# A scan that projects its tiles 0.75 steps apart in place of 0.84, with the first choice of rows, the mean rows and the last shifts inside its last steps

## The chip, the cores and the metric

The kernel runs on one core of a Trainium2 chip. The metric is the device time in microseconds. Names of engines: PE (matmul), DVE, ACT and POOL (the vector, scalar and general engines) and SP, whose queue issues most DMAs.

## What is computed

`x` is 4096 x 512 and `adj` is 4096 x 4096 with about four ones in a row. A graph attention over the layer-normalised rows is added to x, then a feed-forward block with a light part for all rows and a heavy part for 512 routed ones.

```python
x = x + gnn(layernorm(x), adj, ...)
x = x + ffn(layernorm(x)[None], ...)[0]

def gnn(y, adj, W_q, b_q, W_k, b_k, W_v, b_v):
    q, k, v = y @ W_q.T + b_q, y @ W_k.T + b_k, y @ W_v.T + b_v
    z = scale * (q @ k.T) * adj
    z = where(z == 0.0, -10000.0, z)
    return relu(softmax(z, axis=1) @ v)
```

## The kernel before

The kernel has three stages with a barrier behind each: `scan_and_project`, `attend_listed`, `feed_forward` (between the last two lies `attend_all`, for graphs whose rows have too many ones, which these inputs do not need). The change lies in the first.

The first stage has two jobs, each over 32 tiles of 128 rows, and lays them into one loop of steps that every engine runs in its own order. Step `s` scans adjacency tile `s`: SP loads 2 MB into one of four buffers (`load_adj`, which for tile `s + 4` waits in step `s` until tile `s` is both scanned and counted), DVE finds the places of the ones with four FIND_INDEX8 (`scan`, L456) and after each fourth tile makes keys of them (`keys`), and ACT counts the ones (`count`, L568). The table `X_STEP` says in which step tile `t` of x is projected, one or two tiles a step. For such a tile: DVE's statistics two steps ahead (once for four tiles), POOL normalises (`normalise`, L386; always one tile ahead), ACT casts the high half (`high_rows`, L574), POOL takes the low half (`low_rows`, L391), PE turns the tile (`turn`) and sums the mean, ACT leaves the turned tile (`leave_turned`, L579), PE makes the query (`queries`) a step later, ACT leaves it one step after that (`leave_q`, L585), and SP stores y (`store_y`) in the tile's own step and q (`store_q`) three steps later, both behind that step's adjacency load. Every fourth tile DVE turns a product into shifts (`shift`), three steps behind the tile.

For the attention the rows are put in order of their number of ones. For the first half of the rows DVE makes ranks in step 19 (`rank_tokens`, L124 to L132), POOL scatters 16 record tiles by rank into DRAM, three behind each step from `SCATTER0_STEP` (`scatter`, L136), SP reads them back as `rk` in step `RECORDS0_STEP` (L336), and DVE copies the token numbers and makes the lists of rows to gather for four groups (`choose_rows`, L98 to L105). The scatter waits for the ranks inside POOL's loop over tiles, so tiles behind it on POOL wait as well. The next stage begins with POOL's gathers by these lists.

DMAs of SP go in the order in which SP comes to them, and SP waits in order:

```python
for step in range(STEPS):
    if step + ADJ < NT:
        load_adj(step + ADJ)
    ...
    for t in x_at(step):
        store_y(t)
    ...
    if step == RECORDS0_STEP:
        sp.wait_ge(rank_out, 16 * HALF)
        sp.dma_start(keep["rk"][...], rank_halves[0]).then_inc(rk_in, 16)
```

Of the kernel before, what the change touches and what calls it, by code (L numbers as in the profile page):

```python
# [7 lines left out]
ALU = mybir.AluOpType  # L8
ACT = mybir.ActivationFunctionType
# [7 lines left out]
N = 4096  # L17
# [4 lines left out]
NT = N // P  # L22
KC = D // P
GROUP = 4
NG = NT // GROUP
# [13 lines left out]
TOKEN, SHIFT, MEAN, SIGMA, REC = KEYS, KEYS + 1, KEYS + 2, KEYS + 3, KEYS + 4  # L39


HALF = NT // 2
# [51 lines left out]
def choose_rows(dve, chain, keep, g):  # L94
    mine = slice(g * GROUP, (g + 1) * GROUP)
    rk, top_keys = keep["rk"], keep["top_keys"]
    for u in range(g * GROUP, (g + 1) * GROUP):
        last = dve.max(top_keys[:, u, 0:FIRST], rk[:, TILES[u], 0:KEYS])  # L98
        if K_OF[u] > FIRST:
            chain.step(last)  # L100
            chain.step(dve.match_replace(keep["spare"][:, :], top_keys[:, u, 0:FIRST], rk[:, TILES[u], 0:KEYS], 0.0))
            last = dve.max(top_keys[:, u, FIRST:MOST], keep["spare"][:, :])
    chain.step(last)
    chain.step(dve.tensor_scalar(keep["valid"][:, mine, :], top_keys[:, mine, :], 0.0, None, ALU.is_gt))
    return dve.tensor_scalar(keep["idx"][:, mine, :], top_keys[:, mine, :], -1.0, 0.0, ALU.add, ALU.max)  # L105
# [88 lines left out]


ADJ = 4
FIRST_X, X_STEPS = 4, 27
X_STEP = [FIRST_X + t * X_STEPS // NT for t in range(NT)]
STEPS = NT + 3
RANK0_STEP = HALF + 1  # L200
SCATTER0_STEP = X_STEP[HALF - 1] + 4
PER_SCATTER = 3
RECORDS0_STEP = NT - 2


def x_at(step):

    return [t for t in range(NT) if X_STEP[t] == step]


def scan_and_project(nc, keep, x, adj, wq, bq, wk, bk, wv_t, bv, gl, w1l, w2l, gh, b1l, b2l, b1h,
                     ytab, qtab, ranktab, sem):
    with ExitStack() as ctx:
# [25 lines left out]
        part_i, hi_mask, lo_mask = sb("part_i", [P, 1], I32), sb("hi_mask", [P, 1], F32), sb("lo_mask", [P, 1], F32)  # L239
# [10 lines left out]
        ym_hi, ym_lo, ym_part = (sb(n, [32, D], F16) for n in ("ym_hi", "ym_lo", "ym_part"))  # L250
# [5 lines left out]
        ps_y = pb("ps_y", [P, D], F32)  # L256
# [6 lines left out]
        rank_out, rk_in = sem("rank_out0"), sem("rk_in0")  # L263
# [9 lines left out]
        summed, mean_high, noted, mean_rows, idx_ready, prep = sems("summed", "mean_high", "noted", "mean_rows", "idx_ready0", "prep0")  # L273
# [6 lines left out]
        with nc.Block() as block:  # L280
            @block.sync
            def _(sp):
# [13 lines left out]
                def store_q(t):  # L296
                    sp.wait_ge(q_left, t + 1)
                    sp.dma_start(q_tiles[t], q32[:, t % 4]).then_inc(q_out[t % 4], 16)
# [16 lines left out]
                for step in range(STEPS):  # L315
# [18 lines left out]
                    if step == RECORDS0_STEP:  # L334
                        sp.wait_ge(rank_out, 16 * HALF)
                        sp.dma_start(keep["rk"][:, 0:HALF, :].rearrange("p b n -> p (b n)"), rank_halves[0]).then_inc(rk_in, 16)  # L336
                for t in x_at(STEPS - 3) + x_at(STEPS - 2) + x_at(STEPS - 1):
                    store_q(t)
                sp.wait_ge(biases_in, 32)
                for r in range(4):  # L340
                    sp.wait_ge(y_out[r], 16 * NT // 4)
# [90 lines left out]
            def _(dve):  # L432
                ch = Chain(dve, dve0)
# [49 lines left out]
                def shift(g):  # L483
                    dve.wait_ge(c_full, g + 1)
                    ch.step(dve.tensor_scalar(c_part[:, g % 2], ps_c[g % 2][:, :, 0], ZS / (YS * MS), c0[:, 0:1], ALU.mult, ALU.add))
                    dve.scalar_tensor_tensor(rec[:, g * GROUP:(g + 1) * GROUP, SHIFT], ps_c[g % 2][:, :, 1], ZS / (YS * MS),
                                             c_part[:, g % 2], ALU.mult, ALU.add).then_inc(c_read, 1)
# [12 lines left out]
                for step in range(STEPS):  # L500
# [36 lines left out]
                    if step == RANK0_STEP + 2:  # L537
                        dve.wait_ge(prefixed, 1)
                        rank_tokens(dve, ch, w, ps_r, 0).then_inc(ranked, 1)
                dve.wait_ge(rk_in, 16)  # L540
                dve.tensor_copy(keep["tok"][:, 0:HALF], keep["rk"][:, 0:HALF, TOKEN])
                for g in range(NG // 2):
                    choose_rows(dve, ch, keep, g).then_inc(idx_ready, 1)
                dve.wait_ge(mean_high, 1)
                ch.step(dve.scalar_tensor_tensor(ym_lo[:, :], ps_y[0:32, :], 1.0 / N, ym_hi[:, :], ALU.mult, ALU.subtract))
                ch.step(dve.tensor_scalar(ym_part[:, :], ym_hi[:, :], hi_mask[0:32, :], None, ALU.mult))
                dve.scalar_tensor_tensor(keep["ym"][:, :], ym_lo[:, :], lo_mask[0:32, :], ym_part[:, :], ALU.mult, ALU.add)
                for t in x_at(STEPS - 3) + x_at(STEPS - 2) + x_at(STEPS - 1):
                    if t % GROUP == GROUP - 1:
                        shift(t // GROUP)  # L550
                dve.wait_ge(c_read, NG)
                dve.tensor_copy(keep["cs"][:, :], rec[:, :, SHIFT])

# [1 line left out]
            def _(act):  # L555
                ch = Chain(act, act0)
# [25 lines left out]
                def leave_q(t):  # L582
                    act.wait_ge(q_full, t + 1)
                    wait(act, q_out[t % 4], 16 * (t // 4))
                    act.activation(q32[:, t % 4], ps_q[t % 2][:, :], ACT.Copy, scale=1.0 / MS).then_inc(q_left, 1)  # L585
# [38 lines left out]
                for step in range(STEPS):  # L624
# [15 lines left out]
                        leave_q(t)  # L640
                    if step in weight_parts:
                        weight_parts[step]()
                act.wait_ge(summed, 1)
                act.activation(ym_hi[:, :], ps_y[0:32, :], ACT.Copy, scale=1.0 / N).then_inc(mean_high, 1)
                for t in x_at(STEPS - 2) + x_at(STEPS - 1):
                    leave_q(t)

            @block.tensor
            def _(pe):
# [36 lines left out]
                def queries(t):  # L686
                    g, s = t // GROUP, t % GROUP
                    if t == 0:
                        pe.wait_ge(m_ready, KC)
                        pe.wait_ge(u_ready, 1)  # L690
                        pe.wait_ge(rows_ready, 1)
                        pe.wait_ge(w_high, 1)
                    pe.wait_ge(t_left, t + 1)
                    wait(pe, q_left, t - 1)
                    if s == 0:
                        wait(pe, c_read, g - 1)
                    for c in range(KC):
                        for e, f in PASSES:
                            pe.matmul(ps_q[t % 2][:, :], y_t[:, t % 3, e, c, :], m_hl[:, c, f, :],  # L699
                                      start=(c == 0 and e + f == 0), stop=False, skip_group_check=True)  # L700
                        pe.matmul(ps_c[g % 2][:, s, :], y_t[:, t % 3, 0, c, :], u_hl[:, c, :], start=(c == 0), stop=False,
                                  skip_group_check=True)
                        last = pe.matmul(ps_c[g % 2][:, s, 0:1], y_t[:, t % 3, 1, c, :], u_hl[:, c, 0:1], start=False,
                                         stop=(c == KC - 1), skip_group_check=True)
                    if s == GROUP - 1:
                        last.then_inc(c_full, 1)
                    pe.matmul(ps_q[t % 2][:, :], c_ms[:, :], wrow[:, :], start=False, stop=True, skip_group_check=True).then_inc(q_full, 1)
# [5 lines left out]
                for step in range(STEPS):  # L713
# [6 lines left out]
                        prefix_classes(pe, keep, ps_r, 0).then_inc(prefixed, 1)  # L720
                    if step == X_STEP[NT - 1]:
                        sum_up()
                for t in x_at(STEPS - 1):
                    queries(t)


RING = 41
# [1358 lines left out]
```

## Time and profile before

| what | us |
|---|---|
| median of three runs (lowest, highest) | 873.18 (871.83, 880.41) |
| the profiled execution, its own time | 871.88 |
| its span, first to last instruction | 870.1 |
| first stage, start of the span to the next stage's first gather | 267.0 |

The profile has one execution. Times of rows are microseconds from the start of the span, lengths are microseconds or, where marked, nanoseconds. A wait is put down to what ended it. Of an issue on SP's queue the time to landing is that from the issue's start to its completion.

### The profile page before, as it was taken

Reading aid. Unit: us, or ns where it says so; the run is one execution under the profiler, and the core shown is the slowest. Engines: PE = TensorE matmul, PEld = TensorE weight load, DVE = VectorE, ACT = ScalarE, POOL = GpSimd, SP = SyncE. Lnnn points to the kernel's source line nnn. Section 1 sums busy time; section 2 is a strip of 40 time slices with the busy share of each in tenths; the row PEclk is TensorE's granted clock in tenths of the full one; section 3 lists DMA queues with packets and bytes.
Section 4 is the critical chain, followed back from the end, with each engine's and each line's share of the span. In section 5 each row is a group of like instructions: output and inputs, shape, how many; then the busy total and the mean of one; then the engine's idle time right before and its main releaser. Section 6 shows DMA issues by size and latency. Waiting matters only on the chain. (4 is left out here: it accounts for less than half of the span.)

```text
span 870.1 us, 10487 instructions
## 1 busy us (share of the span) xinstructions
PE 668.9 (77%) x3209; PEld 322.5 (37%) x3209; DVE 580.5 (67%) x1686; ACT 467.1 (54%) x719; POOL 432.4 (50%) x422
## 2 busy tenths in 40 slices
PE   5667567757780177879997979999639989799896
PEld 2333233323340023334443434444325545354342
DVE  3897885988985636468858698774515489757500
ACT  3777688966890124446756466767526680037300
POOL 2245357778625777777767577574110024541000
PEclk9867888969995587989999999999859998899999
DMA  9999999999965655579998688712258857662000
GB/s 334 398 410 401 336 399 402 412 333 405 393 235 182 216 179 173 182 245 282 290 254 264 204 273 276 249 63 74 85 171 279 291 163 262 229 218 98 1 25 24
DMA packets 82821, 211.22 MB, mean 243 GB/s; under 512 B 13124, under 2 KB 14148, under 8 KB 82760
## 3 DMA queue, kind: packets, MB, share of 16 engines
q1 hardware_dynamic: 59784, 139.60, 43.2%
q0 software_dynamic: 22976, 70.90, 26.7%
q8 instruction: 28, 0.46, 0.2%
q14 instruction: 33, 0.27, 0.1%
HBM read 166.85 MB, written 43.61 MB: 242 GB/s over the span
## 5 line engine op out<-in xcount | busy, mean ns | idle before, releaser
L876 POOL DMA_INDIRECT y_src<-qytab,idx x160 | 164.3, 1027 | 55.0 <-issue 46.6
L456 DVE FIND_INDEX8 raw<-ones,adj_sb 128x8 uint32<-128x1032 f32 x128 | 154.5, 1225 | 0.0
L915 PE MATMUL u_bank<-y_src,diag 128*128 128x512 f32 x320 | 145.1, 600 | 3.9 <-ACT diag L977 3.9
L1070 DVE CUSTOM_DVE_ANT_0 dot_junk<-own_src,y_src,rk 128x512 f32<-128x512 f32 x160 | 110.2, 748 | 53.1 <-DMA y_src<-qytab,idx 51.3
L568 ACT ACTIVATE counted_junk<-adj_sb 128x4096 f16<-128x4096 uint32 x32 | 115.8, 3620 | 14.8 <-DMA adj_sb<-in_adj 14.8
L933 PE MATMUL o_bank<-wv,mix_t 128*128 128x512 f16 x384 | 101.0, 419 | 28.3 <-DVE mix_t L1102 28.3
L699 PE MATMUL ps_q<-m_hl,y_t 128*128 128x512 f16 x384 | 104.1, 411 | 5.4 <-ACT q L585 4.6
L915 PEld LDWEIGHTS u_bank<-y_src,diag 128*128 128x128 f32 x320 | 58.9, 192 | 67.4 <-issue 66.9
L386 POOL TENSOR_SCALAR y<-xg,mv,rstd 128x512 f32<-128x512 f32 x32 | 66.6, 2082 | 29.2 <-DMA qytab<-y 24.7
L1627 POOL DMA_INDIRECT out<-res,tok x32 | 31.3, 978 | 94.9 <-DVE res L1690 91.8
L679 PE MATMUL ps_t<-ident,y_rows 128*128 128x128 f16 x256 | 24.0, 248 | 67.8 <-POOL y_rows L391 67.8
L933 PEld LDWEIGHTS o_bank<-wv,mix_t 128*128 128x128 f16 x384 | 37.8, 105 | 82.5 <-DVE mix_t L1102 31.2
L391 POOL TENSOR_TENSOR y_rows<-y,y_rows 128x512 f16<-128x512 f32 x32 | 37.1, 1160 | 47.8 <-ACT y_rows L574 47.7
L1109 DVE CUSTOM_DVE_ANT_0 x<-val,x_tok 128x512 f32<-128x512 f32 x32 | 22.2, 695 | 53.9 <-ACT val L1001 49.6
L977 ACT ACTIVATE diag<-ident,z 128x128 f32<-128x128 f32 x160 | 49.9, 389 | 12.4 <-DVE z L1094 12.4
L579 ACT ACTIVATE y_t<-ps_t 128x1024 f16<-128x1024 f16 x32 | 32.8, 1025 | 39.0 <-PE ps_t L679 39.0
L2034 PE MATMUL ps_o<-w2l_hl,g_hl 128*128 128x512 f16 x192 | 52.7, 399 | 0.0
L863 POOL DMA_INDIRECT own_src<-qytab,tok x32 | 33.5, 1046 | 37.2 <-POOLq L84 15.4
L890 POOL DMA_INDIRECT nattab<-shares,tok x32 | 32.4, 1012 | 37.7 <-DVE shares L1138 28.6
L2017 PE MATMUL ps_h<-res,w1l_hl 128*128 128x512 f16 x192 | 50.1, 387 | 0.9 <-DMA res<-y2ttab 0.9
L679 PEld LDWEIGHTS ps_t<-ident,y_rows 128*128 128x128 f16 x256 | 18.2, 111 | 79.0 <-POOL y_rows L391 78.0
L1006 ACT ACTIVATE square_junk<-x,mean_neg 128x512 f32<-128x512 f32 x32 | 23.0, 720 | 41.9 <-DVE mean_neg L1112 41.5
(339 smaller groups left out, 1237.4 us busy)
## 6 DMA issues: line engine op xcount, KB each, us to landing
adj_sb<-in_adj SPq DMA_DIRECT2D x32, 2048.0 KB, 11.7
xg<-in_x SPq DMA_DIRECT2D x8, 1024.0 KB, 13.3
qytab<-y SPq DMA_DIRECT2D x32, 256.0 KB, 11.3
qytab<-q SPq DMA_DIRECT2D x32, 256.0 KB, 11.3
x1tab<-x SPq DMA_DIRECT2D x32, 256.0 KB, 4.4
y2ttab<-y_t SPq DMA_DIRECT2D x32, 256.0 KB, 3.6
res<-y2ttab SPq DMA_DIRECT2D x8, 1024.0 KB, 5.6
res<-x1tab SPq DMA_DIRECT2D x8, 1024.0 KB, 6.2
```

What stands on the lines that cost most here:

```text
L386: pool.tensor_scalar(y32[:, t % 4], xg[:, g % 2, s], mv[:, g % 2, s, 0:1], rstd[:, g % 2, s:s + 1], ALU.subtract, ALU.mult).then_inc(y_rea ...
L456: last = dve.max_index(raw[:, t // GROUP % 2, t % GROUP, r * FIRST:(r + 1) * FIRST], ones8[:, :], adj_sb[:, t % ADJ, r, :])
L568: act.activation(counted_junk[:, :].rearrange("p (r j) -> p r j", r=SEGS), adj_sb[:, t % ADJ, :, 0:SEG].bitcast(U32), ACT.Sign, accum_out= ...
L679: last = pe.transpose(ps_t[t % 2][:, m, :], y_rows[:, t % 3, m // KC, m % KC * P:(m % KC + 1) * P], keep["ident16"][:, :])
L699: pe.matmul(ps_q[t % 2][:, :], y_t[:, t % 3, e, c, :], m_hl[:, c, f, :], start=(c == 0 and e + f == 0), stop=False, skip_group_check=True)
L876: pool.indirect_dma_start(out=y_src[:, c % RING, :], out_offset=None, in_=qy_rows, in_offset=bass.IndirectOffsetOnAxis(ap=idx[:, u, n:n + ...
L915: pe.matmul(u_bank[b][:, :], diag[:, (CHUNK0[u] + n) % DIAGS, :], y_src[:, (CHUNK0[u] + n) % RING, :], start=(n == 0), stop=False, skip_gr ...
L933: pe.matmul(o_bank[u % 2][:, :], mix_t[:, u % 2, k, e, :], keep["wv"][:, k, f, :], start=(k == 0 and e + f == 0), stop=False)
L977: ins = act.activation(diag[:, (CHUNK0[u] + n) % DIAGS, :], keep["ident"][:, :], ACT.Copy, scale=z[:, u, n:n + 1])
L1070: dve.tensor_tensor_reduce(out=dot_junk[:, c % JUNK], in0=own_src[:, u % QR, 0], in1=y_src[:, c % RING], scale=1.0, scalar=rk[:, TILES[u], ...
L2017: last = pe.matmul(ps_h[2 * (g % 2) + c][:, :], w1l_sb[:, e, k, c * P:(c + 1) * P], y_in_t[g % 2][:, :, k, f, :], start=(k == 0 and e + f ...
L2034: last = pe.matmul(ps_o[t % 2][:, :], g_hl[:, g, e, c, s * P:(s + 1) * P], w2l_sb[:, f, c, :], start=False, stop=(c == HIDDEN - 1 and e == 1))
```

## The change

The numbers that set the steps change: the 32 tiles of x lie in 24 steps (`X_STEPS`, 27 before), so that `X_STEP` is 4, 4, 5, 6, 7, 7, 8, ... 27 where it was 4, 4, 5, 6, 7, 8, ... 30; from step 4 on every third step has two tiles and the others one (before, five steps of 27 had two). What follows from the table moves with it: statistics, projection, stores, shifts, and the first scatter (`SCATTER0_STEP`, 19 in place of 20). The read of the records goes from step 30 to 27. DVE's token copy and the choice of the first of four groups go from behind the loop into step 28, the mean's high half (ACT) into step 28 and its low half and the mean rows (DVE) into step 29. The pieces behind the loops that took up the last tiles are gone, as no tile is left for them. No instruction of the computation is added or dropped.

```diff
-FIRST_X, X_STEPS = 4, 27
+FIRST_X, X_STEPS = 4, 24
...
-RECORDS0_STEP = NT - 2
+RECORDS0_STEP = NT - 5
+CHOICE0_STEP = NT - 4
+MEAN_STEP = X_STEP[NT - 1] + 1
...
                     if step == RECORDS0_STEP:
                         sp.wait_ge(rank_out, 16 * HALF)
                         sp.dma_start(keep["rk"][:, 0:HALF, :].rearrange("p b n -> p (b n)"), rank_halves[0]).then_inc(rk_in, 16)
-                for t in x_at(STEPS - 3) + x_at(STEPS - 2) + x_at(STEPS - 1):
-                    store_q(t)
...
-                dve.wait_ge(rk_in, 16)
-                dve.tensor_copy(keep["tok"][:, 0:HALF], keep["rk"][:, 0:HALF, TOKEN])
-                for g in range(NG // 2):
+                    if step == CHOICE0_STEP:
+                        dve.wait_ge(rk_in, 16)
+                        dve.tensor_copy(keep["tok"][:, 0:HALF], keep["rk"][:, 0:HALF, TOKEN])
+                        choose_rows(dve, ch, keep, 0).then_inc(idx_ready, 1)
+                    if step == MEAN_STEP + 1:
+                        dve.wait_ge(mean_high, 1)
+                        ch.step(dve.scalar_tensor_tensor(ym_lo[:, :], ps_y[0:32, :], 1.0 / N, ym_hi[:, :], ALU.mult, ALU.subtract))
+                        ch.step(dve.tensor_scalar(ym_part[:, :], ym_hi[:, :], hi_mask[0:32, :], None, ALU.mult))
+                        dve.scalar_tensor_tensor(keep["ym"][:, :], ym_lo[:, :], lo_mask[0:32, :], ym_part[:, :], ALU.mult, ALU.add)
+                for g in range(1, NG // 2):
                     choose_rows(dve, ch, keep, g).then_inc(idx_ready, 1)
-                dve.wait_ge(mean_high, 1)
...
-                act.wait_ge(summed, 1)
-                act.activation(ym_hi[:, :], ps_y[0:32, :], ACT.Copy, scale=1.0 / N).then_inc(mean_high, 1)
-                for t in x_at(STEPS - 2) + x_at(STEPS - 1):
-                    leave_q(t)
+                    if step == MEAN_STEP:
+                        act.wait_ge(summed, 1)
+                        act.activation(ym_hi[:, :], ps_y[0:32, :], ACT.Copy, scale=1.0 / N).then_inc(mean_high, 1)
```

Three places in the engines' orders show it. First SP, from the load of the last adjacency tile (`adj_sb<-in_adj`, in step 27) to the end of the stage; `qytab<-y32` stores a y, `qytab<-q32` a q, `rk<-ranktab` reads the records. Before:

```order
L290 DMA adj_sb<-in_adj 128x4x1024
L294 DMA qytab<-y32 128x512
L298 DMA qytab<-q32 128x512
L294 DMA qytab<-y32 128x512
L298 DMA qytab<-q32 128x512 x2
L294 DMA qytab<-y32 128x512
L298 DMA qytab<-q32 128x512
L294 DMA qytab<-y32 128x512
L298 DMA qytab<-q32 128x512
L336 DMA rk<-ranktab 128x576
L298 DMA qytab<-q32 128x512 x3
```

And now:

```order
L292 DMA adj_sb<-in_adj 128x4x1024
L296 DMA qytab<-y32 128x512
L300 DMA qytab<-q32 128x512
L338 DMA rk<-ranktab 128x576
L300 DMA qytab<-q32 128x512 x4
```

Between the load and the read of the records stood nine stores of y and q; now there are two. Second DVE, in the last steps (MAX_INDEX is the scan's instruction, four to a tile). Before, from the shift that follows the scan of step 29 to the token copy:

```order
L485 TENSOR_SCALAR c_part<-ps_c,c 128x4
L486 SCALAR_TENSOR_TENSOR rec<-ps_c,c_part 128x4
L456 MAX_INDEX raw<-ones,adj_sb 128x8 x4
L450 COPY rec<-mv 128x4
L451 RECIPROCAL rec<-rstd 128x4
L456 MAX_INDEX raw<-ones,adj_sb 128x8 x4
L462 SCALAR_TENSOR_TENSOR spot<-raw,jbase 128x128
L465 SCALAR_TENSOR_TENSOR rec<-raw,spot 128x4x32
L467 TENSOR_SCALAR spot,listed<-rec 128x128
L485 TENSOR_SCALAR c_part<-ps_v,c 128x4
L486 SCALAR_TENSOR_TENSOR rec<-ps_v,c_part 128x4
L541 CAST tok<-rk 128x16
```

And now, from the scan of step 28 to that of step 30 and its shift:

```order
L456 MAX_INDEX raw<-ones,adj_sb 128x8 x4
L542 CAST tok<-rk 128x16
L98 MAX top_keys<-rk 128x8 x4
L104 TENSOR_SCALAR valid<-top_keys 128x64
L105 TENSOR_SCALAR idx<-top_keys 128x64
L456 MAX_INDEX raw<-ones,adj_sb 128x8 x4
L546 SCALAR_TENSOR_TENSOR ym_lo<-ps_y,ym_hi 32x512
L547 TENSOR_SCALAR ym_part<-ym_hi,hi_mask 32x512
L548 SCALAR_TENSOR_TENSOR ym<-ym_lo,lo_mask,ym_part 32x512
L456 MAX_INDEX raw<-ones,adj_sb 128x8 x4
L485 TENSOR_SCALAR c_part<-ps_v,c 128x4
L486 SCALAR_TENSOR_TENSOR rec<-ps_v,c_part 128x4
```

The token copy stood behind all scans; now the scans of steps 29, 30 and 31 stand behind it, the last of them behind these rows. Third POOL, around the first scatter of three record tiles (`ranktab<-rec,rank_i`); `w2l_hl` is made behind tile 19, each pair of `y32` and `y_rows` rows is one tile normalised and the low half of the one before it. Before:

```order
L404 TENSOR_TENSOR w2l_hl<-wk_sb,w2l_hl 128x1024
L136 DMA ranktab<-rec,rank_i 4096x36 x3
L386 TENSOR_SCALAR y32<-xg,mv,rstd 128x512
L391 TENSOR_TENSOR y_rows<-y32,y_rows 128x512
L386 TENSOR_SCALAR y32<-xg,mv,rstd 128x512
L391 TENSOR_TENSOR y_rows<-y32,y_rows 128x512
```

And now:

```order
L404 TENSOR_TENSOR w2l_hl<-wk_sb,w2l_hl 128x1024
L386 TENSOR_SCALAR y32<-xg,mv,rstd 128x512
L391 TENSOR_TENSOR y_rows<-y32,y_rows 128x512
L136 DMA ranktab<-rec,rank_i 4096x36 x3
L386 TENSOR_SCALAR y32<-xg,mv,rstd 128x512
L391 TENSOR_TENSOR y_rows<-y32,y_rows 128x512
```

The scatter moved from behind the low half of tile 19 to behind that of tile 20, which was in step 20 and is in step 19 now.

## Rows read from the trace of the kernel before

**Rows 1.** Busy time by stretches, its columns in the first line.

```profile
core 0: us, PE busy (x) PEld busy (x) DVE busy (x) ACT busy (x) POOL busy (x), PEclk, DMA share, GB/s
...
100.00:178.00 78.00, 53.87 (x374) 26.97 (x374) 58.79 (x122) 68.24 (x65) 48.02 (x30) 0.89 1.03 402
178.00:188.00 10.00, 3.56 (x17) 1.91 (x18) 10.00 (x20) 2.49 (x4) 8.17 (x7) 0.50 0.82 292
...
235.70:248.00 12.30, 10.42 (x84) 5.46 (x82) 12.27 (x23) 11.11 (x10) 6.36 (x4) 1.00 1.03 399
248.00:265.00 17.00, 9.37 (x69) 4.58 (x67) 12.44 (x49) 12.39 (x14) 1.16 (x1) 0.95 0.30 108
```

**Rows 2.** Waits, 60 to 262 us: total, times, longest (us).

```profile
ACT y_t L579 <- PE ps_t L679: 38.5, 15, 8.3
```

**Rows 3.** Timeline of SP (start, length in us; operation) at the tail.

```profile
235.69 0.55 SPq L290 DMA_DIRECT2D adj_sb<-in_adj  x1
...
237.81 0.44 SPq L294 DMA_DIRECT2D qytab<-y  x1
...
250.31 0.43 SPq L336 DMA_DIRECT2D rk<-ranktab  x1
```

**Rows 4.** Timeline of ACT, end of tile 27's count.

```profile
235.42 0.20 ACT L568 ACTIVATION_READ_ACCUMULATOR counted_junk<-adj_sb 128x1 f32 x1
```

**Rows 5.** Line L290, the issue at 235.69 alone.

```profile
DMA to landing us min/median/max: 10.2/10.2/10.2
```

**Rows 6.** Timeline of DVE behind its last scan; idle time in brackets.

```profile
258.69 0.22 DVE L485 TENSOR_SCALAR c_part<-ps_v,c 128x4 f32<-128x4 f32 x1 [3.90 <-PE ps_v L703]
...
259.03 0.17 DVE L541 CAST tok<-rk 128x16 int32<-128x16 f32 x1
...
259.95 0.47 DVE L98 MAX8 top_keys<-rk 128x8 f32<-128x32 f32 x4
...
262.98 0.67 DVE L545 SCALAR_TENSOR_TENSOR ym_lo<-ps_y,ym_hi 32x512 f16<-32x512 f32 x1
...
264.73 0.17 DVE L552 COPY cs<-rec 128x32 f32<-128x32 f32 x1
```

**Rows 7.** DMA issues of the whole execution: KB each, median us to landing.

```profile
adj_sb<-in_adj SPq DMA_DIRECT2D x32, 2048.0 KB, 11.7
...
qytab<-y SPq DMA_DIRECT2D x32, 256.0 KB, 11.3
...
rk<-ranktab SPq DMA_DIRECT2D x2, 288.0 KB, 4.1
```

**Rows 8.** Timeline of ACT behind the ranks.

```profile
185.51 1.02 ACT L579 ACTIVATE y_t<-ps_t 128x1024 f16<-128x1024 f16 x1 [8.29 <-PE ps_t L679]
...
187.43 3.62 ACT L568 ACTIVATE counted_junk<-adj_sb 128x4096 f16<-128x4096 uint32 x1
190.94 0.20 ACT L568 ACTIVATION_READ_ACCUMULATOR counted_junk<-adj_sb 128x1 f32 x1
```

**Rows 9.** Timeline of DVE, last instruction of the ranks.

```profile
176.91 0.17 DVE L132 SCALAR_TENSOR_TENSOR rank_i<-rank_tile,row_f 128x16 int32<-128x16 int32 x1
```

**Rows 10.** Timeline of SP, adjacency loads behind the ranks.

```profile
181.94 0.55 SPq L290 DMA_DIRECT2D adj_sb<-in_adj  x1
...
191.21 0.55 SPq L290 DMA_DIRECT2D adj_sb<-in_adj  x1
```

**Rows 11.** Line L336, the read of the records.

```profile
DMA to landing us min/median/max: 3.0/3.0/3.0
```

**Rows 12.** Line L298, the issue of a q at 237.20.

```profile
DMA to landing us min/median/max: 10.0/10.0/10.0
```

**Rows 13.** Timeline of DVE, keys and two scans.

```profile
232.70 0.62 DVE L462 SCALAR_TENSOR_TENSOR spot<-raw,jbase 128x128 f32<-128x128 uint32 x1
...
234.01 0.09 DVE L456 MATCH_VALUE_LOAD raw<-ones,adj_sb 128x8 f32 x1
...
243.65 0.20 DVE L485 TENSOR_SCALAR c_part<-ps_c,c 128x4 f32<-128x4 f32 x1
```

More of the change, by code:

```diff
@@ L539, in _ @@
                         rank_tokens(dve, ch, w, ps_r, 0).then_inc(ranked, 1)
-                dve.wait_ge(rk_in, 16)
-                dve.tensor_copy(keep["tok"][:, 0:HALF], keep["rk"][:, 0:HALF, TOKEN])
-                for g in range(NG // 2):
-                    choose_rows(dve, ch, keep, g).then_inc(idx_ready, 1)
-                dve.wait_ge(mean_high, 1)
[L545 to L550, printed above, removed]
+                    if step == CHOICE0_STEP:
[8 more added lines that the diff above has]
+                for g in range(1, NG // 2):
+                    choose_rows(dve, ch, keep, g).then_inc(idx_ready, 1)
                 dve.wait_ge(c_read, NG)
@@ L722, in _ @@
                         sum_up()
-                for t in x_at(STEPS - 1):
-                    queries(t)
 RING = 41
```

## The prediction

> **What bounds the kernel now.** I read the busy time by stretches first. From 100 to 178 us the DMA engines move 402 GB/s and from 235.7 to 248 us 399; from 178 to 188 us it is only 292, and behind 248 us 108 [rows 1]. So the scan runs with full DMA queues until the last adjacency tile is in, and then comes a tail of 17 us in which the queues are mostly empty. In the full stretch no compute engine is busy throughout: ACT 68.2 of 78 us, DVE 58.8. The waits agree [rows 2]: ACT's largest wait is 38.5 us for turned tiles, and there is none for an adjacency tile. Loads, stores and counts drive each other in a loop whose fixed quantity is bytes.
>
> The tail is read from the issue of the last adjacency tile, 235.69 us [rows 3]. It is issued there because ACT has just ended the count of tile 27 (235.42 + 0.20) [rows 4], and it lands 10.2 us later [rows 5]. DVE, done with its last scan and keys, then stands 3.90 us for the last group's shift product, and from 258.69 to 264.90 does the shift, the four choices, the mean rows and a copy [rows 6]. The barrier waits for that. From the issue of the last tile to the end of DVE's work it is 29.2 us. What comes behind the barrier has the same instructions and moves as a block.
>
> The page has one execution of 871.88 us with a span of 870.1; I sum against that. It is 1.3 us under the median of the three runs (873.18) and inside their spread. One per cent (8.7 us) is about what a measurement of this kernel can tell from no change.
>
> **The change, part by part.** *Tiles closer together.* 32 tiles now lie in steps 4 to 27 where they lay in 4 to 30. Ahead of the last adjacency load, which stays in step 27, SP now issues three more stores of y and three more of q: 6 x 256 KB [rows 7], 1.57 MB, at 402 GB/s 3.9 us. The total of bytes is the same, but these leave the tail, where the queue had room, and enter the stretch where it had none. Above, the bound is ACT's work on three tiles ahead of the same count: leaving a turned tile, leaving a q and a cast take 1.92 us (185.51 to 187.43) [rows 8], three times 5.8. Below, it is nothing, if the thin stretches take the bytes in. I take 3.9, since 78 us at 402 GB/s is what the loop shows. There are also eight steps with two tiles in place of five; what that may cost beyond this is in the next term's range.
>
> *The scatter of the ranks.* The ranks are made in step 19, before and now. POOL's first scatter stood behind tile 19, in step 20; now it stands behind tile 20, the first of the two in step 19, so the step of slack is gone. Before, the ranks came at 177.08 [rows 9]; then POOL did three scatters, normalised a tile and took a low half, and ACT got the step's second turned tile at 185.51, after 8.29 us idle, and could end the next count only at 191.14 [rows 8]. That is 14.1 us behind the ranks. The adjacency load between (181.94) [rows 10] was tied to DVE's scan, 4.9 us behind the ranks, since ACT had that count done already. Now that count stands behind the stalled tile too, so its load comes 14.1 us behind the ranks, and the queue gets one adjacency tile less in that stretch. What was queued lasts some 10 us. Before, 10 us at 292 in place of 402 GB/s cost 2.7 us. Bounds: nothing more, if DVE makes the ranks earlier against ACT than before (its statistics for x now come two steps ahead of them and not one); at most the 9.3 us between the two loads (181.94 and 191.21), less 1.3 us that two stores fill, so 8. I take 3, nearer to the low end, since ACT has 10 us idle in 78 and can send the loads behind the stall closer together.
>
> *First choice into step 28, read of the records into step 27.* This is the part that I expect to go the wrong way. Before, the read took 3.0 us [rows 11]: it was issued at 250.31, with the queue running dry. Now SP issues it right behind the last adjacency tile, a y and a q, so 2.1 us behind that tile (237.81 is the third issue behind 235.69) [rows 3]. A q issued in that place landed after 10.0 us [rows 12], 0.2 us from the tile's own time: what follows a tile on SP's queue lands behind it. So the records come 12.1 us behind the tile's issue. Lower bound: tile, y, q and records are 2.92 MB [rows 7], 7.3 us at 402 GB/s, and 2.3 us of the 3.0 are not transfer: 9.6. Upper: 2.1 plus the scan's median of 11.7 for a tile [rows 7], 13.8.
>
> By the Trainium skill (DMA: Bandwidth & Descriptors, "Anatomy of one DMA") a DMA costs about 2.0 us plus its bytes by 436 GB/s; as an estimate the records would take 2.7 us. The row for the read alone (3.0 us) agrees, the row for a store in the full queue (10.0 us) doesn't.
>
> DVE reaches that wait early. It ended scan 27 at 232.7, 3.0 us ahead of the tile's issue; keys take 1.3 us (232.70 to 234.01), undo and shift of step 27 some 0.6 and scan 28 4.8 us (234.01 to 243.65 holds two scans) [rows 13]. So it stands from 3.7 us behind the issue on, for 8.4 us. Behind the wait stands, on DVE's queue, all that is left: token copy and first choice 0.92, three scans 14.46, mean rows 1.75 (262.98 to 264.73), a shift 0.34, keys 1.31, three choices 3.03 and the copy 0.17: 22.0 us [rows 6, 13]. Only the barrier waits for that, and it takes all of it. DVE ends 12.1 + 22.0 = 34.1 us behind the tile's issue, where it was 29.2: 4.9 us more, between 2.4 and 6.6. The mean rows and the last shift cost nothing new: the same instructions stand ahead of the last scans instead of behind them, and ACT has the mean's high half ready before DVE asks.
>
> Sum: 3.9 + 3 + 4.9 = 11.8 us, so 883.7.
>
> **The rivals.** *A: the wait for the records alone.* The loop absorbs the stores and the longer scatter stall; the tail costs 2.4 to 6.6. Time 874 to 878.5. For it: ACT's 10 us idle in 78; against it: 402 GB/s held over all of them.
>
> *B: the records are in time, not slower.* The read passes the queued tile and lands in the 1.6 us between its issue (2.1) and DVE's question (3.7); it decides at the point where the read lands ahead of the end of scan 28. Then DVE ends 3.7 + 22.0 = 25.7 us behind the tile's issue, 3.5 less than before; with the stretch's 3.9 that is 872, without it 868. For it: 3.0 us for the read alone; against it: 10.0 and 10.2 us in the queue.
>
> The formula of the Trainium skill named above belongs to B: with 2.7 us DVE would stand about a microsecond.
>
> *C: the double steps dry the queue.* The scatter stall costs its full 8 us, and stretch and tail their upper ends: 5.8 + 8 + 6.6 = 20.4 us, 892. For it: the thin stretch of before follows such a step, and there are eight now. Against it: most of the five of before left none.
>
> **How the numbers follow.** The forecast (all three terms near what I took, 879 to 888) 0.55; A 0.24; B 0.10; C and what lies between it and the forecast 0.11. Likeliest 883.7. The range runs from A's lower part, 875, to C's, 891; B and the ends of A and C are left out. Slower by over 1% means over 881.9: most of the forecast and C, 0.53. Within 1%: the rest of the forecast, A and B, 0.45. Faster by over 1% would need more than B gives: 0.02.
>
> **What would show it.** Term one: the last adjacency tile is issued near 242.6 us (235.7 + 3.9 + 3), and the rate stays near 400 GB/s ahead of it. Term two: ACT idles over 8 us for a turned tile behind count 19, the gap between adjacency issues there is over 14 us, and the rate over 10 us falls under 292 GB/s. Term three: DVE's copy of the tokens waits for the records some 8 us, the read lands 9 to 12 us after its issue, and DVE ends 34 us behind the tile's issue. I am wrong if the records land within 5 us, if the last tile is issued at 236 or earlier, or if the stages behind the barrier differ by over 2 us.

## The result, and the profile after

| | before | changed |
|---|---|---|
| median us (lowest, highest; runs) | 874.35 (871.83, 880.41; 4) | 894.88 (892.85, 898.28; 4) |
| profiled execution, its own time | 871.88 | 893.34 |
| first stage, to the next stage's first gather | 267.0 | 283.8 |

The ratio is 1.023, 95% interval [1.0175, 1.0286]: slower, and by 20.5 us where 11.8 was forecast. A second measurement of the same kernel (run a_again below) gave 1.0179 [1.0131, 1.0227], 14.8 us. Both are slower than before and above the forecast. Above the range, which ended at 891, the first lies clearly; the second does so by its median (891.29) but not as a difference: 14.8 us on top of the 873.18 us of before would be 888.0.

SP's timeline of the changed kernel, with the adjacency loads around the ranks and at the tail:

```profile
178.31 0.55 SPq L292 DMA_DIRECT2D adj_sb<-in_adj  x1
192.96 0.55 SPq L292 DMA_DIRECT2D adj_sb<-in_adj  x1
...
247.18 0.55 SPq L292 DMA_DIRECT2D adj_sb<-in_adj  x1
249.03 0.47 SPq L338 DMA_DIRECT2D rk<-ranktab  x1
```

The last tile's issue answers to [rows 3]: 247.18 in place of 235.69, 11.5 us later. The records' read stands 1.85 us behind it. Line L338 alone gives its landing, against the 3.0 us of [rows 11]:

```profile
DMA to landing us min/median/max: 10.8/10.8/10.8
```

DVE's timeline in the tail, idle time in brackets, against [rows 6]:

```profile
237.43 0.22 DVE L485 TENSOR_SCALAR c_part<-ps_c,c 128x4 f32<-128x4 f32 x1 [1.53 <-PE ps_c L702]
...
259.90 0.17 DVE L542 CAST tok<-rk 128x16 int32<-128x16 f32 x1 [17.24 <-DMA rk<-ranktab]
...
265.65 0.66 DVE L546 SCALAR_TENSOR_TENSOR ym_lo<-ps_y,ym_hi 32x512 f16<-32x512 f32 x1
...
272.21 0.19 DVE L485 TENSOR_SCALAR c_part<-ps_v,c 128x4 f32<-128x4 f32 x1
...
281.48 0.18 DVE L552 COPY cs<-rec 128x32 f32<-128x32 f32 x1
```

DVE stands 17.24 us for the records, and then has 22 us of work with no further wait of note: it ends at 281.66, 34.5 us behind the last tile's issue (before: 29.2).

Busy time by stretches of the changed kernel, columns as in [rows 1]:

```profile
100.00:178.00 78.00, 57.80 (x395) 28.65 (x393) 56.70 (x123) 66.80 (x64) 49.06 (x30) 0.89 1.02 390
178.00:188.00 10.00, 1.81 (x11) 1.27 (x12) 9.83 (x24) 1.88 (x4) 8.21 (x6) 0.53 1.04 410
188.00:196.00 8.00, 8.00 (x59) 3.96 (x58) 7.96 (x19) 8.00 (x9) 5.92 (x7) 0.94 0.43 130
196.00:247.20 51.20, 36.21 (x257) 18.24 (x256) 36.18 (x74) 40.09 (x38) 37.56 (x28) 0.90 1.00 371
247.20:260.00 12.80, 8.85 (x67) 4.27 (x65) 0.10 (x2) 10.55 (x11) 0.00 (x0) 1.00 0.98 392
264.00:283.80 19.80, 0.00 (x0) 0.00 (x0) 17.74 (x52) 3.45 (x2) 0.00 (x1) 0.50 0.00 0
```

and two stretches of the kernel before that [rows 1] does not hold:

```profile
188.00:196.00 8.00, 8.00 (x60) 4.04 (x59) 5.27 (x10) 8.00 (x6) 7.02 (x7) 0.98 0.99 348
196.00:235.70 39.70, 28.09 (x192) 13.84 (x191) 34.89 (x76) 30.82 (x30) 31.48 (x25) 0.91 1.03 401
```

Three things are to be seen. The thin stretch behind the ranks is 188 to 196 us (130 GB/s) where it was 178 to 188 (292). The loop is thinner elsewhere too: 390 in place of 402 GB/s ahead of the ranks, 371 in place of 401 behind them. And from 264 us to the end of the stage no byte moves: DVE works off what stood behind its wait (17.74 of 19.80 us busy), while the queue is empty.

ACT's timeline behind the ranks, against [rows 8], and POOL's first scatter:

```profile
187.26 1.02 ACT L579 ACTIVATE y_t<-ps_t 128x1024 f16<-128x1024 f16 x1 [8.12 <-PE ps_t L678]
...
192.68 0.20 ACT L568 ACTIVATION_READ_ACCUMULATOR counted_junk<-adj_sb 128x1 f32 x1
```

```profile
179.14 1.23 POOL L136 DMA_INDIRECT ranktab<-rec,rank_i  x1 [4.03 <-DVE rank_i L132]
```

ACT's stall is of the old size (8.12 and 8.29 us), but the count behind it now ends at 192.88, and only then comes an adjacency load: 14.65 us between two of them.

The stages behind the barrier are the same instructions: 607.8 us of span from the first gather on, 603.1 before. So the profiled 21.5 us divide into 11.5 to the last issue, 5.3 from there to the first gather, and 4.7 behind it.

### The profile page after: what moved, and what is told of

It reads as the page before. It is cut to its first block and busy times, and to the rows that moved or that the text cites. A ratio compares the mean times of both kernels' runs of the same rounds, so it can differ in the third digit from the quotient of the medians.

```text
span 891.6 us, 10485 instructions
## 1 busy us (share of the span) xinstructions
PE 674.3 (76%) x3209; PEld 325.8 (37%) x3209; DVE 576.7 (65%) x1686; ACT 467.7 (52%) x719; POOL 430.2 (48%) x422
## 5 line engine op out<-in xcount | busy, mean ns | idle before, releaser
L873 POOL DMA_INDIRECT y_src<-qytab,idx x160 | 162.5, 1016 | 58.1 <-issue 46.3
L912 PE MATMUL u_bank<-y_src,diag 128*128 128x512 f32 x320 | 147.1, 607 | 3.9 <-ACT diag L974 3.9
L930 PE MATMUL o_bank<-wv,mix_t 128*128 128x512 f16 x384 | 98.2, 410 | 28.5 <-DVE mix_t L1099 28.5
L1624 POOL DMA_INDIRECT out<-res,tok x32 | 31.3, 977 | 96.7 <-DVE res L1687 94.3
L930 PEld LDWEIGHTS o_bank<-wv,mix_t 128*128 128x128 f16 x384 | 37.1, 103 | 80.4 <-DVE mix_t L1099 31.3
L698 PEld LDWEIGHTS ps_q<-m_hl,y_t 128*128 128x128 f16 x384 | 31.4, 101 | 39.1 <-ACT y_t L579 13.8
## 6 DMA issues: line engine op xcount, KB each, us to landing
adj_sb<-in_adj SPq DMA_DIRECT2D x32, 2048.0 KB, 11.4
qytab<-q SPq DMA_DIRECT2D x32, 256.0 KB, 10.8
```

The lines of the kernel that those rows point to most:

```text
L873: pool.indirect_dma_start(out=y_src[:, c % RING, :], out_offset=None, in_=qy_rows, in_offset=bass.IndirectOffsetOnAxis(ap=idx[:, u, n:n + ...
L912: pe.matmul(u_bank[b][:, :], diag[:, (CHUNK0[u] + n) % DIAGS, :], y_src[:, (CHUNK0[u] + n) % RING, :], start=(n == 0), stop=False, skip_gr ...
L930: pe.matmul(o_bank[u % 2][:, :], mix_t[:, u % 2, k, e, :], keep["wv"][:, k, f, :], start=(k == 0 and e + f == 0), stop=False)
```

## The experiments

Ratios are of each run to the kernel before, timed on the same chip together with it; differences between the medians of two other rows can be off by a few us where their columns "before" differ. "Issue" is the start of the last adjacency load, "gather" the start of the next stage's first gather, each in the profiled execution.

| run | median us (n) | before (n) | ratio [95%] | issue | gather behind issue | span from gather |
|---|---|---|---|---|---|---|
| before | | | | 235.69 | 31.4 | 603.1 |
| changed | 894.88 (4) | 874.35 (4) | 1.023 [1.0175, 1.0286] | 247.18 | 36.6 | 607.8 |
| e1_choice_end | 880.89 (10) | 875.20 (20) | 1.0077 [1.0054, 1.0099] | 244.35 | 27.1 | 606.0 |
| e2_scatter_20 | 890.45 (4) | 875.20 (20) | 1.0165 [1.0111, 1.0219] | 243.09 | 37.1 | 609.7 |
| e3_both | 878.90 (10) | 875.20 (20) | 1.004 [1.0012, 1.0068] | 240.60 | 26.8 | 606.7 |
| e4_choice_only | 882.54 (5) | 875.20 (20) | 1.0079 [1.0053, 1.0105] | 237.41 | 37.2 | 607.7 |
| e5_closer_only | 876.25 (10) | 876.38 (25) | 1.0013 [0.9987, 1.0039] | 241.41 | 25.0 | 603.2 |
| e6_before_scatter_21 | 874.82 (12) | 876.38 (25) | 0.9998 [0.9971, 1.0025] | 237.52 | 31.4 | 609.1 |
| e7_read_25 | 881.87 (6) | 876.38 (25) | 1.0071 [1.0045, 1.0098] | 247.11 | 26.4 | 609.3 |
| b_again | 875.07 (1) | 876.38 (25) | | 235.87 | 31.3 | 606.1 |
| a_again | 891.29 (4) | 876.45 (17) | 1.0179 [1.0131, 1.0227] | 246.53 | 36.3 | 607.4 |
| e8_choices_first | 876.70 (12) | 876.45 (17) | 1.0009 [0.9983, 1.0035] | 235.49 | 31.4 | 606.2 |
| e9_shift_last | 873.59 (12) | 875.81 (23) | 0.9964 [0.9942, 0.9985] | 235.64 | 28.9 | 606.0 |
| e10_mean_early | 874.03 (12) | 875.81 (23) | 0.9985 [0.9959, 1.0011] | 235.79 | 29.9 | 605.0 |

### e1_choice_end: the changed kernel without the choice in step 28

```diff
-                    if step == CHOICE0_STEP:
-                        dve.wait_ge(rk_in, 16)
-                        dve.tensor_copy(keep["tok"][:, 0:HALF], keep["rk"][:, 0:HALF, TOKEN])
-                        choose_rows(dve, ch, keep, 0).then_inc(idx_ready, 1)
...
-                for g in range(1, NG // 2):
+                dve.wait_ge(rk_in, 16)
+                dve.tensor_copy(keep["tok"][:, 0:HALF], keep["rk"][:, 0:HALF, TOKEN])
+                for g in range(NG // 2):
```

> The changed kernel with the token copy and the first choice back behind the loop; the read of the records stays in step 27. If the wait for the records is what holds DVE, the 17.2 us wait goes, but another shows behind scan 29: the mean rows then wait for ACT's high half, which in the changed kernel ended at 256.0 us. From there 1.8 for the mean rows, two scans, shift, keys, four choices and copy, 16.8 us, to 272.8 in place of 281.7: 8.9 us less than the changed kernel, about 886. If the wait only took up time in which DVE would have stood for adjacency tiles anyway, no change: 895.

Its median is 14.0 us under the changed kernel's first one and 10.4 us under its second (a_again). DVE's timeline:

```profile
252.37 0.68 DVE L542 SCALAR_TENSOR_TENSOR ym_lo<-ps_y,ym_hi 32x512 f16<-32x512 f32 x1 [5.05 <-ACT ym_hi L643]
...
265.18 0.17 DVE L546 CAST tok<-rk 128x16 int32<-128x16 f32 x1
```

The records no longer hold anything; DVE stands 5.05 us for the mean's high half instead. The gather comes 27.1 us behind the issue and not 36.6.

### e2_scatter_20 and e3_both: the first scatter in step 20 again

```diff
-SCATTER0_STEP = X_STEP[HALF - 1] + 4
+SCATTER0_STEP = X_STEP[HALF - 1] + 5
```

e3 has this edit and that of e1.

> The changed kernel with its first scatter a step later (step 20, behind tile 22). If the scatter behind tile 20 costs DMA time by holding the second tile of step 19, the gap of 14.7 us between adjacency issues goes below 10, the rate from 188 to 196 us rises from some 130 GB/s to near 400, and the last adjacency tile is issued 3 to 5 us earlier: about 891. If the ranks' wait is only carried a step on, or the loop makes the time up later, 894 to 896.

> The changed kernel with the first choice behind the loop and the first scatter a step later. If the two costs are apart and add, 8.9 + 4 us less than the changed kernel: about 882. What is left against the kernel before is then the closer tiles and the mean rows' wait. If one hides the other, 886.

Against its partner the last issue is 4.1 us (e2; 3.4 against a_again) and 3.8 us (e3, against e1) earlier; the medians fall by 4.4 us (0.8 against a_again) and by 2.0 us (e1 and e3, timed together). Stretches of e2:

```profile
178.00:188.00 10.00, 8.49 (x65) 4.52 (x66) 9.83 (x26) 10.00 (x10) 6.88 (x6) 1.00 1.04 407
188.00:196.00 8.00, 4.71 (x33) 2.15 (x31) 7.97 (x17) 4.37 (x6) 6.34 (x6) 0.85 1.04 416
```

The 130 GB/s are gone from 188 to 196. Part of the stall only moves on: in e2 the next two adjacency loads stand at 191.38 and 202.85, 11.5 us apart, and e3 moves 345 GB/s from 196 to 240 us, e1 358.

### e4_choice_only: the kernel before with the read in step 27 and the choice in step 28

```diff
-RECORDS0_STEP = NT - 2
+RECORDS0_STEP = NT - 5
+CHOICE0_STEP = NT - 4
...
+                    if step == CHOICE0_STEP:
+                        dve.wait_ge(rk_in, 16)
+                        dve.tensor_copy(keep["tok"][:, 0:HALF], keep["rk"][:, 0:HALF, TOKEN])
+                        choose_rows(dve, ch, keep, 0).then_inc(idx_ready, 1)
```

> The kernel before with one part of the change alone: the read of the records in step 27 and the token copy and first choice in step 28; tiles 0.84 steps apart and all else as before. If the wait alone costs what the rows of before say, the records land near 248 us, DVE stands some 9 us behind scan 28 and ends 5.5 us later than before: about 880. If it is hidden behind the late shift product of before, 874.

```profile
250.26 0.17 DVE L543 CAST tok<-rk 128x16 int32<-128x16 f32 x1 [9.50 <-DMA rk<-ranktab]
```

The early choice makes the kernel before slower by itself: 7.3 us by the medians; in the profiles 5.9 us lie between issue and gather. The read lands 10.7 us behind its issue, and DVE's last copy ends 35.1 us behind the last tile's.

### e5_closer_only: the closer tiles alone

This is the changed kernel with the scatter in step 20 and the choice and the mean rows behind DVE's loop (the records' read stays in step 27, the mean's high half in step 28).

> Only the closer tiles of the change: 24 steps in place of 27 for x, first scatter a step later as before (step 20), all four choices and the mean rows behind the loop; the records' read stays in step 27, where nobody waits for it. Theory: six stores more ahead of the last adjacency load, so that it is issued some 4 us later than in the kernel before (about 240.5), and a tail without any wait: 10.5 us to the last tile's landing, a scan 4.8, keys 1, choices 4, mean rows and copy 2, 22.5 us behind that issue in place of 29.2. First gather at 265 where it was 267; total 873 to 876, no change. Rival: eight steps with two tiles cost more than the bytes, and the last load is issued at 244 or later: 879.

The closer tiles alone change nothing that can be measured in the time. The last tile is issued 5.7 us later, and the gather is 6.4 us closer behind it: no shift is left to wait for at the end, and the stores that went ahead of the tile are missing behind it.

### e6_before_scatter_21: the kernel before with its scatter one step later

> The kernel before with one number changed: the first scatter a step later (step 21). If the scatter inside a step with two tiles empties the DMA queue in the kernel before too (292 GB/s from 178 to 188 us), the rate there rises to 400 and all behind it comes 2.5 to 3 us earlier: about 872 beside 875. If it is just carried a step on, no change.

A step more of slack buys nothing: 326 GB/s from 178 to 188 us (before 292), the last issue at 237.52, ratio 0.9998. DVE then waits 6.02 us for the last shift's product, where it was 3.90. With the old spacing the scatter's place has no price in that direction; with tiles 0.75 apart a step less had one.

### e7_read_25: the changed kernel with its read of the records two steps earlier

```diff
-RECORDS0_STEP = NT - 5
+RECORDS0_STEP = NT - 7
```

> The changed kernel with the read of the records two steps earlier (step 25), behind the load of tile 29 and not behind that of tile 31. If the wait is the read's place in SP's queue, the records land some 11 us behind an issue near 236, at 247 to 248: DVE waits 5 us in place of 17, then for the mean's high half (256), and ends some 9.5 us earlier: 885 where the changed kernel has 895. If the wait came from somewhere else (the scatters' landing, say), 895.

The first line is SP's issue of the read, the second line L338's time to landing, the others are DVE's:

```profile
236.64 0.46 SPq L338 DMA_DIRECT2D rk<-ranktab  x1
DMA to landing us min/median/max: 11.2/11.2/11.2
...
247.84 0.17 DVE L542 CAST tok<-rk 128x16 int32<-128x16 f32 x1 [2.76 <-DMA rk<-ranktab]
...
255.32 0.68 DVE L546 SCALAR_TENSOR_TENSOR ym_lo<-ps_y,ym_hi 32x512 f16<-32x512 f32 x1 [1.65 <-ACT ym_hi L645]
```

The read, issued at 236.64, again takes 11.2 us, now behind another tile, but of that only 2.76 us are a wait. With the choice still in step 28, 13.0 us of the changed kernel's time are gone (9.4 against a_again). So neither place costs by itself: with the read two steps earlier (e7) or the choice behind the loop (e1) most of the loss is gone. What costs is a wait one step behind a read that the last tile's load holds back.

### b_again and a_again: both kernels once more

> The kernel before once more, for a second profile: what lies behind the barrier took 603.1 us in the first one (870.1 less 267.0) and 606 to 610 in five profiles of kernels that have the same instructions there. If that spread is one of executions, this one gives 603 to 610; if the changed first stage does it, 603 again.

> The changed kernel once more, unchanged. Three questions. How far its last adjacency issue is the same from one execution to the next: it was 247.18 us in the first profile and 247.11 in the variant that reads the records in step 25, so if the scatter in step 19 costs what I now think (4 to 5 us beyond the closer tiles' 5 to 6), it lies at 246 to 248; if the size in the first profile was one execution's luck, at 243 to 245 as the sum of the recorded terms had it. How much of the 4.7 us behind the barrier is the kernel's: my theory is none, it is the spread of executions, which is 603.1 to 609.7 us over ten profiles, so it comes out anywhere in 603 to 610 here; the rival is that the kernels whose DVE waits in the loop always have the longer rest (607.7 to 609.7 so far, the others 603.1 to 609.1 with a mean of 605.7), so over 607 again. DVE's wait for the records: 15 to 18 us. Time 893 to 896 us.

Issue and gather repeat: 235.87 and 31.3 for before; 246.53 and 36.3 for the changed kernel, DVE's wait 16.54 us. The part behind the barrier repeats less well, 606.1 and 607.4.

### e8, e9, e10: filling the wait that the kernel before does have

[rows 6] show DVE idle for 3.90 us ahead of the last shift, with the choices behind it ready to be made. e8 was to move that shift behind the choices, but the piece of code that it moved is reached by no tile (the last shift is in step 33, inside the loop): its order is that of before, and so is its time. What was expected of it was tested only by e9.

> The kernel before with one edit: the last group's shift goes from ahead of the token copy to behind the four choices, so that the 3.90 us that DVE waits for the shift's product (254.8 to 258.7) are filled with the copy and the choices (3.95 us from its rows). It takes what the change was after without its costs: no read of the records in the full queue, no tile moved. Theory: DVE then waits next for ACT's high half of the mean, which ends at 260.4 in the profile of before, so DVE ends near 262.4 in place of 264.9 and the next stage's first gather comes 2 to 3 us earlier, from 31.3 us behind the last adjacency issue to 28.5 to 29.5. Time 1.5 to 3 us under the kernel before, ratio 0.997 to 0.998. Rival one: the last q stores, which SP can issue only at 260.6, hold the barrier, and nothing is gained: 31 us behind the issue, ratio 1.000. Rival two: the records, issued at 250.31 and landed at 253.3, are late in a fuller queue and DVE waits for them: slower than before.

e9 moves the shift itself:

```diff
-                        if t % GROUP == GROUP - 1:
+                        if t % GROUP == GROUP - 1 and t < NT - 1:
                             shift(t // GROUP)
...
                     choose_rows(dve, ch, keep, g).then_inc(idx_ready, 1)
+                shift(NT // GROUP - 1)
                 dve.wait_ge(mean_high, 1)
```

> The kernel before with its last shift behind the four choices. The run e8 was meant to do this, but the last shift stands in step 33 inside the loop and not in the piece behind it, so e8 left the order as it was; here it is moved. Theory: the 3.90 us that DVE waits for the shift's product (254.8 to 258.7) are filled with the token copy and the choices (3.95 us); the next thing late is ACT's high half of the mean, which ends at 260.4. DVE ends near 262.4 in place of 264.9, 26.7 us behind the last adjacency issue in place of 29.2; the first gather, 31.3 behind it, comes to 28.8. Time 2 to 3 us under the kernel before, ratio 0.997. Rival one: the last q stores, which SP can issue only at 260.6, hold the barrier, and the gather stays at 30 to 31 behind the issue, ratio 0.999 to 1.000. Rival two: the records, landed at 253.3 in the profile of before, are late and DVE waits for them, up to the 4 us again.

> The same, and with the mean's two parts earlier: ACT makes the high half in step 30, behind the last turned tile and ahead of its last count, and DVE the low half and the mean rows ahead of the token copy. DVE's queue behind the last keys (254.8) is then 1.75 + 3.95 + 0.34 + 0.17 = 6.2 us without a wait: it ends near 261.1, 25.4 us behind the last adjacency issue. ACT's counts end about 0.6 us later. Theory: the last q stores (issued at 260.6 plus 0.6, some 3 us to landing) are then what the barrier waits for, so the gather comes 28 to 29 us behind the issue and the time is 2 to 3 us under the kernel before, no better than the first edit alone; rival: DVE alone decides, the gather comes 27.5 us behind the issue, 3.8 us under the kernel before, ratio 0.9956.

DVE's timeline in e9:

```profile
258.57 0.22 DVE L485 TENSOR_SCALAR c_part<-ps_v,c 128x4 f32<-128x4 f32 x1
258.82 0.17 DVE L486 SCALAR_TENSOR_TENSOR rec<-ps_v,c_part 128x4 f32<-128x4 f32 x1
260.37 0.68 DVE L546 SCALAR_TENSOR_TENSOR ym_lo<-ps_y,ym_hi 32x512 f16<-32x512 f32 x1 [1.38 <-ACT ym_hi L642]
```

The wait for the shift's product is gone, the mean's high half is late next, by 1.38 us, and the gather comes 28.9 us behind the issue as forecast: 0.9964 [0.9942, 0.9985], faster than the kernel before by some 2 to 3 us (the interval allows 1.3 to 5.1). In e10, where the mean is to be ready sooner, DVE asks for it before ACT has it:

```profile
256.64 0.68 DVE L541 SCALAR_TENSOR_TENSOR ym_lo<-ps_y,ym_hi 32x512 f16<-32x512 f32 x1 [1.72 <-ACT ym_hi L643]
```

It still ends later than e9 (262.98 and 262.30), its gather is at 29.9 behind the issue, where 28 to 29 was expected, and its ratio, 0.9985, cannot be told from one.

## Why the prediction was right in direction and wrong in size

**Term three, the records behind the last tile (4.9 us): right.** The read took 10.8 us, within the 9 to 12 given. DVE ended 34.5 us behind the tile's issue (forecast 34.1), in e4 35.1. The wait itself was 17.24 us and not 8.4, because DVE ends scan 28 at 242.66, 4.5 us *ahead of* the last tile's issue and not 3.7 behind it. That is no second cost: whatever DVE gains ahead of the wait, it stands longer in it, as the end hangs on the issue, the landing and the 22 us behind. It does change what taking the wait away is worth: with closer tiles and without this wait the gather follows the issue by 25.0 to 27.1 us, so e1 and e7 give back 13 to 14 us by the medians (9 to 10 against a_again), and in the profiles 9.5 and 10.2 us lie between issue and gather.

The formula of the Trainium skill (DMA: Bandwidth & Descriptors, "Anatomy of one DMA"), which is fitted there to DMAs issued by the general engine, gives an estimate of 2.7 us for this read, which SP issues. The measured 3.0 us agree where the read stood alone; 10.8 and 11.2 us behind a queued 2 MB load don't. The same page ("Queues, rings and completion order") says that a DMA's semaphore increment lands only behind every earlier write from the same DMA engine. By that rule the read's completion comes behind what stands ahead of it on the same DMA engines; the traces agree (10.8 and 11.2 us for 288 KB, where [rows 5] has 10.2 for 2 MB and the changed kernel's own last tile took 10.8).

**Term one, six more stores ahead of the last tile (3.9 us): the step that failed.** It priced the closer tiles by their bytes alone, at 402 GB/s, "since 78 us at 402 GB/s is what the loop shows", and gave the eight double steps no cost in the sum; the text left them to the range of the next term. But that rate belongs to the old spacing. The runs with the scatter put back in step 20 show the closer tiles without the earlier scatter: their last issue is at 240.60 (e3), 241.41 (e5) and 243.09 us (e2), 4.9 to 7.4 us behind the 235.69 of before, where the term had 3.9. The changed loop moves 390 GB/s from 100 to 178 us and 371 from 196 us to the last issue. Set against 402 and 401, 78 x 12 is 0.94 MB or 2.3 us, and 51.2 x 30 is 1.54 MB or 3.8 us. The first of the two is partly one execution's: the kernels with closer tiles moved 390 to 400 GB/s there (the changed kernel 390 and 392, e1 399, with its issue at 244.35), the old spacing 398 (e4) to 405 (e6). The second came again in a_again (368 GB/s from 196 us to its last issue).

What slows the loop can be read but was not tested. ACT waits for POOL's and PE's parts of the second tile of a step, the count behind comes late, and with it the load. ACT's timeline has it in the double step 22; the load behind that count is issued at 219.69 us, 10.63 us after the one ahead of it:

```profile
213.99 1.02 ACT L579 ACTIVATE y_t<-ps_t 128x1024 f16<-128x1024 f16 x1 [4.09 <-PE ps_t L678]
```

The sum of such waits hardly tells the kernels apart. From 60 to 285 us (total, times, longest) it is

```profile
ACT y_t L579 <- PE ps_t L678: 43.7, 18, 8.1
```

and 38.5 us in [rows 2], where the stretch is 23 us shorter: 19% of it in both. POOL tells more. From its first scatter to its last it is idle for no longer than 1.2 us at a time, in both kernels. The first and the last line of each pair are starts of a tile's normalisation, seven tiles apart, first in the kernel before and then in the changed one:

```profile
181.19 2.08 POOL L386 TENSOR_SCALAR y<-xg,mv,rstd 128x512 f32<-128x512 f32 x1
...
226.07 2.08 POOL L386 TENSOR_SCALAR y<-xg,mv,rstd 128x512 f32<-128x512 f32 x1 [2.37 <-DMA qytab<-y]
```

```profile
182.93 2.08 POOL L386 TENSOR_SCALAR y<-xg,mv,rstd 128x512 f32<-128x512 f32 x1
...
226.75 2.07 POOL L386 TENSOR_SCALAR y<-xg,mv,rstd 128x512 f32<-128x512 f32 x1
```

Seven tiles take 44.9 us (2.4 of them the wait at the end) and 43.8 us, with as many scatters between them: POOL does them hardly faster when they are asked for more often. At 0.84 steps apart they carry the scan through 5.9 steps, at 0.75 through 5.3. As an estimate, the 0.66 of a 2 MB tile between them is 1.4 MB, 3.4 us at 402 GB/s. That is a good part of the 5.2 us that the lower rates behind 178 us come to (3.8 above and 1.4 of the stall below). The prediction looked for its bound at ACT, DVE and the bytes and had no price for POOL. This is the mechanism of rival C, the double steps that dry the queue; its weight was set too low by "most of the five of before left none". No run varied the number of double steps with the bytes held, or the scatters' share of POOL.

**Term two, the scatter beside tile 20 (3 us): right within what the runs can tell.** The signs were as forecast: ACT idle 8.12 us for the turned tile, 14.65 us between the loads. From 178 to 196 us the changed kernel moves 5.14 MB (4.10 + 1.04) and before moves 5.70 MB (2.92 + 2.78): 0.56 MB, 1.4 us. But putting the scatter back brought the last issue forward by 3.4 to 4.1 us, and the medians down by 4.4 or 0.8 and by 2.0, so the stall's later effects are larger than its own stretch. I take 1 to 4 us.

By the experiments, then, the last issue comes 11.5 us later as 7.4 (e2) and 4.1. The bytes say the same in another division: 3.9 us for the six stores, 6.1 for the lower rates of the two stretches and 1.4 for the stall are 11.4. That sum is bookkeeping, since bytes divided by rates must give the time; it shows where the queue was thin, and not why.

**Behind the barrier (0 us): off by 4.7 in the first pair of profiles, partly by chance.** The prediction took this part to move as a block and named a difference of over 2 us as a sign of being wrong; that sign came. Before's own 603.1 us was at the low end; the same order of instructions gave 606.1 (b_again) and 606.2 (e8), and the changed kernel 607.8 and 607.4. Against the mean of three (605.1) 2.5 us stay. The five profiles with the choice in step 28 have 607.4 to 609.7 us here, the nine others 603.1 to 609.1 with a mean of 605.7. The clock granted to PE, as a mean over the whole span, goes with it: 0.878 to 0.880 in those five, 0.882 where it is 609.1 us and 0.893 in the two shortest (603.1 and 603.2, before and e5). But that mean also holds the first stage, which lasts longer in those five (the gather is at 273.5 us or later) and has PE idle ahead of its end, and behind the barrier the stretch of both kernels of the first pair reads 0.91. The groups overlap, the instructions are the same, and no run singled a cause out, so this stays open.

**The sum.** Issue 11.2, gather behind issue 5.1, the rest 2.5 us, from the means of two profiles of the changed kernel and three of the old order: 18.8 us, between the two timed differences of 20.5 and 14.8. The forecast sum had 6.9, 4.9 and 0 for these three. In the first pair of profiles the difference lies 9.7 us over the forecast (21.5 and 11.8): 4.6 at the last issue, 0.4 behind it, 4.7 behind the barrier, and of the last about half is the spread of executions.

Rival A (the loop absorbs the stores, 874 to 878.5) and rival B (the records in time) fell: the loop did not absorb, and the read did not pass the queued tile. e5 shows what they had right, though: without the early choice the tail shrank by 6.4 us while the last issue came 5.7 us later, and the time stayed the same. That the two sizes were so near each other is no rule that a run shows.

## What to carry to other kernels

Here a small read on the queue of the bulk loads landed behind the load ahead of it (10.5 to 11.2 us in four profiles, 3.0 us alone), so its consumer should stand a full landing later, or the read two steps earlier (e7); a wait in the middle of an in-order engine's queue costs all the work behind it, with no transfer left to cover it. When a spacing of work changes, the old loop's rate is no longer a row to sum with: see first which engine has no idle time left to do the work more often, in this loop POOL while it scatters. Before moving work ahead of a wait, look for the wait already in the tail and fill that one; here one shift moved behind the choices (e9) gave the only gain.

## What the runs showed of the hardware

The same program's stages behind the barrier spread by 3.1 us over three profiles of one instruction order (603.1, 606.1, 606.2), and the last issue by only 0.4 (235.49 to 235.87): for a question of a few us a single profile of the stage at hand was steadier than the whole time. With the queues full this core moved 402 GB/s over 78 us and up to 416 over 8 us, loads and stores together.
